# Scatters of sorted edge rows waited for in batches of two instead of four

### What is the reference?

```python
def _L1_gnn_ref(x, edge_index, edge_attr, u, batch, W1, b1, W2, b2):
    n = x.shape[0]
    src = edge_index[0]
    sums = jax.ops.segment_sum(edge_attr, src, num_segments=n)
    counts = jax.ops.segment_sum(jnp.ones((edge_attr.shape[0],), edge_attr.dtype), src, num_segments=n)
    edge_attr_agg = sums / jnp.maximum(counts, 1.0)[:, None]
    u_expanded = u[batch]
    combined = jnp.concatenate([x, edge_attr_agg, u_expanded], axis=1)
    h = jax.nn.relu(combined @ W1 + b1)
    return h @ W2 + b2
```

### Which lines change?

The batch becomes two scatters. The order of the scatters, their number and their data stay; the two semaphores now alternate every two columns, the waits ahead of batches go from one for each four scatters to one for each two, and each asks for the scatter three places back instead of five. The count that SyncE waits for before it refills a half of `stage` is again all scatters of that half, now 14 on each semaphore.

```diff
-EACH = 4
-PER_TURN = 2 * SC // (TURNS * EACH)
-SPENT = tuple(tuple(sum(1 for b in range((h + 1) * SC // EACH) if b % TURNS == turn) for turn in range(TURNS)) for h in range(2))
-assert NC % (2 * SC) == 0 and SC % EACH == 0 and 2 * SC % (TURNS * EACH) == 0
+EACH = 2
+PER_TURN = SC // TURNS
+assert NC % (2 * SC) == 0 and SC % (TURNS * EACH) == 0
...
                             for turn in range(TURNS):
-                                sp.wait_ge(s_sca[turn], (it * PER_TURN + SPENT[h][turn]) * (16 * EACH))
+                                sp.wait_ge(s_sca[turn], (it * 2 + h + 1) * (16 * PER_TURN))
...
                         for c in range(SC):
-                            batch = (h * SC + c) // EACH
-                            turn = batch % TURNS
+                            turn = c // EACH % TURNS
                             if c % EACH == 0 and not (first and c < TURNS * EACH):
-                                pool.wait_ge(s_sca[turn], (it * PER_TURN + batch // TURNS) * (16 * EACH))
+                                landed = it * (2 * PER_TURN) + h * PER_TURN + c // (TURNS * EACH) * EACH
+                                pool.wait_ge(s_sca[turn], landed * 16)
                                 alone(pool)
...
                     for turn in range(TURNS):
-                        pool.wait_ge(s_sca[turn], 16 * EACH * PER_TURN * (NC // SC // 2))
+                        pool.wait_ge(s_sca[turn], 16 * PER_TURN * (NC // SC))
```

### What does the profiler show before the change?

One profiled execution on the slowest core, in us unless ns is written; L12 is line 12 of the kernel. 1 busy time (PEld: TensorE's weight loads), 2 busy tenths in 40 slices (PEclk: granted clock), 3 DMA queues, 4 the chain that ended last, 5 costly groups with the idle time before them and its releaser, 6 DMA issues. The chain is left out here.

```text
span 3552.4 us, 45935 instructions
## 1 busy us (share of the span) xinstructions
PE 2601.4 (73%) x10972; PEld 1974.1 (56%) x10973; DVE 1324.8 (37%) x3119; ACT 915.1 (26%) x2048; POOL 1827.9 (51%) x1911
## 2 busy tenths in 40 slices
PE   0555656666666777787788209988982999999996
PEld 0444444445554444445545109985661888888764
DVE  6322227778532222212212019964551222222232
ACT  5554333333332223212222000003330111111221
POOL 3777777777776777777777750004342222222221
PEclk9877788888887878777777659987775999999998
DMA  6333333333332212212221215536334444444313
GB/s 205 99 104 105 104 104 105 104 104 105 104 100 82 78 48 78 68 52 73 68 78 48 78 40 159 147 107 198 106 112 176 120 108 108 107 118 112 87 33 95
DMA packets 198073, 357.57 MB, mean 101 GB/s; under 512 B 47450, under 2 KB 131857, under 8 KB 195986
## 3 DMA queue, kind: packets, MB, share of 16 engines
q0 software_dynamic: 83072, 157.64, 17.1%
q1 hardware_dynamic: 112434, 182.03, 16.1%
q10 hardware_dynamic: 2528, 17.46, 1.3%
HBM read 275.03 MB, written 88.35 MB: 102 GB/s over the span
## 5 line engine op out<-in xcount | busy, mean ns | idle before, releaser
L316 POOL DMA_INDIRECT rows<-xn_rows,idx x784 | 747.0, 953 | 299.9 <-issue 285.3
L774 POOL DMA_INDIRECT sorted_edges<-stage,sidx x784 | 751.6, 959 | 269.1 <-issue 202.7
L627 PE MATMUL psum<-rows,shared 128*128 x1984 | 614.4, 474 | 353.4 <-ACT rows L367 343.1
L627 PEld LDWEIGHTS psum<-rows,shared 128*128 128x128 f32 x1984 | 458.3, 238 | 509.5 <-issue 429.3
L367 ACT ACTIVATE rows<-rows,w_c 128x256 f32<-128x256 f32 x784 | 333.9, 496 | 590.9 <-DMA rows<-xn_rows,idx 590.9
L1073 PE MATMUL psum<-hot,rows 128*65 128x128 f32 x2048 | 230.3, 274 | 144.5 <-DVE hot L1091 144.5
L1073 PEld LDWEIGHTS psum<-hot,rows 128*65 128x65 f32 x2048 | 223.6, 138 | 151.6 <-DVE hot L1091 150.6
L1620 PE MATMUL psum<-xr 128*128 128x256 f32 x1344 | 298.8, 381 | 0.9 <-DVE xr L1719 0.9
L1631 PE MATMUL psum<-fw,xr 128*128 x1344 | 297.0, 379 | 0.0
L1620 PEld LDWEIGHTS psum<-xr 128*128 128x128 f32 x1344 | 256.5, 191 | 36.4 <-DVE xr L1719 1.3
L1631 PEld LDWEIGHTS psum<-fw,xr 128*128 128x128 f32 x1344 | 252.1, 190 | 32.5
(11 more groups left out here) (306 smaller groups left out, 3298.5 us busy)
## 6 DMA issues: line engine op xcount, KB each, us to landing
xr<-in_f_W_dram SPq DMA_DIRECT2D x44, 1024.0 KB, 5.0
rows<-sorted_edges SPq DMA_DIRECT2D x260, 132.0 KB, 2.2
stage<-in_attr_dram SPq DMA_DIRECT2D x28, 924.0 KB, 4.6
fw<-in_f_W_dram SPq DMA_DIRECT2D x16, 1024.0 KB, 13.9
rows<-xn_rows,idx POOLq DMA_INDIRECT x784, 2.7
sorted_edges<-stage,sidx POOLq DMA_INDIRECT x784
hidden_parts<-h ACTq DMA_DIRECT2D x7, 1792.0 KB
hx<-hidden_parts SPq DMA_DIRECT2D x7, 1792.0 KB
```

The lines of the kernel that those rows point to most:

```text
L316: pool.indirect_dma_start(out=rows[:, c, :], out_offset=None, in_=xn_d, in_offset=bass.IndirectOffsetOnAxis(ap=idx[:, c:c + 1], axis=0)).t ...
L627: last = nc.tensor.matmul(psum[:, bank(u), 0:D], hot[:, u, c, :], rows[:, ds(slots[k] + c, 1), :].squeeze(1), start=c == 0, stop=c == RUN - 1)
L774: pool.indirect_dma_start(out=edges_d, out_offset=bass.IndirectOffsetOnAxis(ap=sidx[:, h, c:c + 1], axis=0), in_=stage[:, h, c, :], in_off ...
```

### How long did it take before?

| | us |
|---|---|
| median of 3 runs | 3556.62 (3555.22 to 3557.21) |
| the profiled execution | 3555.22, span 3552.4 |
| GpSimd's scatters (L774), 784 | 751.6 busy, 269.1 idle before them |
| first and last scatter start | 1082.2 and 2106.9 |
| first SyncE DMA of the next stage | 2118.8 |
| busy in 1340 to 1600 (260 us) | PE 204.37, DVE 56.77, ACT 65.01, POOL 191.12 |

### Faster or slower?

Change in run time: +1.3%.

The kernel after takes 3601.94 us (median; 3598.64 to 3603.66) against 3555.92 us before: a ratio of 1.0129, with a 95% interval of 1.0111 to 1.0147, so 46 us slower. The profiled execution of after has a span of 3598.3 us.

What follows compares the result with a forecast made beforehand. The prediction took GpSimd's successive scatters to bound the stage. It summed 0 us for the steady run and 0 to 5 us for slowed landings, expecting 3557 us, between 3552 and 3566.

Steps and rivals of the forecast that it cites:

- GpSimd bounds the stage and any delay of a scatter goes into the total: Scatter stage: 784 scatters follow one another while TensorE sits idle 140 us, so any scatter delay reaches the total nearly in full.
- The waits of before hold nothing up: GpSimd's waits in before: idle averages 0.31 us at landings, 0.32 us elsewhere, so moving the waits wins nothing.
- Twice as many waits cost nothing as long as each is satisfied: Waits ahead of scatters on GpSimd: doubling them adds no time if each is satisfied when reached.
- A scatter lands within 2.40 us, so 3.79 us leave a slack of 1.4: Wait three places back: landing and signal take at most 2.40 us, leaving 1.4 us, or about 1.1 before usual idle.
- Where landings are slowed, 0 to 5 us in all: Scatters beside the 924 KB refills or the weights loaded at the stage's start: allowance of 0 to 5 us in all.
- The strongest way to the slower side: Landings often over 3.8 us under other traffic, or 2.2 us holes in 14 loop passes: 31 us, giving 3587 us; slower 0.09.

### Why was the prediction wrong?

The main cause of the 46 us is the distance of the wait under bulk traffic. A scatter that meets a 924 KB refill, a 1792 KB store or the first weights on the DMA engines lands too late for a wait for the scatter three places back, which is reached 3.79 us after that scatter began, and GpSimd, which bounds the stage, stalls. Changing that distance alone, from five places to three, in a kernel with the same number of waits and the same semaphores, cost 48 us (3540.6 to 3588.9 us), of which 42 are stalls at waits for landings. With the waits left at three places, cutting the refills to one column brought the start of the next stage forward by 23.0 us, and cutting the stores as well by another 18.8 us; that kernel took 3557.9 us, against 3554.9 before. Both of these kernels leave part of the computation out; their scatters and waits are those of after.

- *GpSimd bounds the stage and any delay of a scatter goes into the total.* Right. GpSimd's idle time rose by 42.0 us and its busy time by 2.3, the scatters started 1.9 us later, and the next stage started 46.3 us later; the median rose by 46.0.
- *The waits of before hold nothing up.* Right, and it holds under bulk traffic too: with the refills cut to one column and the waits left at five places the next stage started at 2118.5 us, as against 2118.8.
- *Twice as many waits cost nothing as long as each is satisfied.* Right. With as many waits as in after, but at five places, the idle times put down to landings averaged 0.31 us.
- *A scatter lands within 2.40 us, so 3.79 us leave a slack of 1.4.* This is the step that failed. The figure came from the last scatter of a half, which ran in quiet traffic, and was used for all. The trace of after has 2.2 us as the median, and 7.1 as the longest. Wherever a half is refilled, the refill is issued right behind the first scatter, and the wait of the fifth asks for the second: in the half from 1508 us the second landed 4.2 us after it began, and the fifth started 0.80 us behind that, at 5.0 us, so 1.2 us too late. The slack was mis-sized for quiet traffic too: the prediction took off the usual 0.30 us of idle time and had 1.1 us left, where a stalled scatter of GpSimd starts 0.80 us behind the landing, which leaves 0.8 (3.79 less 2.2 and 0.80).
- *Where landings are slowed, 0 to 5 us in all.* This term measured 41.9 us: 19 stalls of 1.2 us at refills (23.1), one at the start (3.2), and seven behind stores (15.6, one of which also met a refill). The prediction named the refills and the weights but counted neither, where a refill comes 26 times in this stage; it left out the stores, which are seven. The trace of before gave a bound: a refill takes 4.6 us to land, and one that was issued at 1485.34 us, 0.87 us ahead of the second scatter of the half (1486.21), is there 3.7 us after that scatter began. That leaves 0.1 us of the 3.79, before anything for a scatter that lands behind it; and it comes 26 times. The packets of that time show that scatters do land behind it. From 1486.5 to 1489 us of before the refill's queue (q1) moves alone, and the packets of the first three scatters (q0) come from 1489 to 1490.2:

```profile
q1 hardware_dynamic: 106, 0.78, 81.0%
...
q0 software_dynamic: 96, 0.10, 23.8%
q1 hardware_dynamic: 28, 0.09, 18.2%
```

- *The strongest way to the slower side.* Its first half, landings of over 3.8 us while other traffic runs, is what happened (68 of the 784 scatters of after). Its time of 3587 us was worked out from the other half, holes of 2.2 us that come with the added waits; these didn't come, six in before and six in after.

The Trainium skill's page "DMA: Bandwidth & Descriptors", section "Issuing engines are not separate DMA queues", states that transfers started by ScalarE, SyncE and GpSimd run on the same 16 DMA engines and interleave. The traces agree that they meet on the engines: scatters issued by GpSimd landed late while a transfer of SyncE ran (4.9 and 4.2 us in the half from 1508 us) or one of ScalarE (5.5 us for a scatter begun at 1218.41, beside a store from 1218.02), and on time (2.2 us, median) otherwise. They show little interleaving at the refills: in that half no packet of a scatter moved in the 2.5 us in which 108 packets of the refill did. By that rule alone one would have asked what the other engines move in those 3.79 us.

So the change tightens a window that cost nothing: at most four scatters may be outstanding instead of eight, and nothing comes in return.

### What carries over to other kernels?

Before a wait is moved closer to the transfer it asks for, compare the time the distance gives with the slowest landing under the bulk transfers of the same stage, not with the landing in quiet traffic, add what the engine needs from the landing to its next start (0.80 us here), and multiply the shortfall by how often those transfers come. An idle time of the usual length ahead of a wait tells only that it was satisfied, not by how much; the duration of every large transfer that runs beside it gives a bound. Let the distance bridge the longest bulk transfer and something on top for the small one's own landing: beside refills that take 4.6 us and stores that take 5.7, three and four places of 1.26 us stalled and five didn't, but for 0.8 us at the loads of the start.

### What did the runs show of the hardware that was not expected?

- The packets of scatters moved behind those of a bulk transfer and not among them. In 25 of the 26 refills of after no packet of a scatter moved between the refill's first packet and 3.6 us after its issue; at a store (1219.5 to 1222.5 us of after) 86 packets of the store moved and none of a scatter. Why they keep this order wasn't isolated.
- A scatter of GpSimd that stalled for a landing started 0.80 us behind it, at each of the 26 stalls of after inside a half. With the second scatter of a half landing 4.2 us after its start, three places (3.79 us) are short by 1.2 us; with the first landing after 4.9, four places (5.05 us) are short by 0.65 (0.7 measured), and five places (6.31 us) suffice.
- Two scatters that met the same refill landed only about 0.5 us apart (0.55 in the median of 20 halves of after), though they were issued 1.28 us apart. So one place more of distance took only about half a microsecond off a stall (1.2 to 0.7 us), while two places took all of it.
- Waits on counts worked out in registers cost GpSimd nothing where they were satisfied: some 195, 390 and 780 of them left the usual idle time between scatters at 0.30 us.
- GpSimd's holes of 2.21 us every 112 scatters, and the 11.9 us between the last scatter and the next stage, hardly changed in all kernels with two semaphores. In those with four, the second figure was 5.1 us with five and with three places and 3.9 with four, and the holes were fewer or shorter: one of 2.1 us with five places, one of 2.1 and then one of 1.3 to 1.4 every 108 scatters with three, one of 2.3 and then one of 0.9 every 110 with four. Both effects together made the kernel with four semaphores and five places 13 us faster than before. What causes them wasn't isolated; they have no part in the 46 us, since before and after have the same holes and the same 11.9 us.
